# Causal zeros by GpSimd after the exponential, and mask scan, mask conversion and first loads at other places, in two attention stages

## What was changed

- In `att0` the by-key products lose their mask matmul. Instead GpSimd runs an affine select over the first 128 columns of `probs` of each diagonal step (four heads at once, 128 steps in all), setting zeros; `values` waits for it.
- By-query and by-key units are put out in groups for two by-key units: the by-query product first in each couple; the by-query mask matmuls of a group come together at its end.
- VectorE scans a mask piece after the turn of the second half of a quad, not of the first.
- GpSimd converts the next batch element's mask in pairs 9, 11, ... 23 of the 32 of a batch element, not 1, 3, ... 15.
- The first quad's first-half queries and keys are loaded alone, then its second-half queries, then mask, V and the second quad. Second-half queries have semaphores of their own.

```diff
-    LOADS = (NCH + 1) * ROWS // DH * 16
+    LOADS = 2 * ROWS // DH * 16
+    LATER_LOADS = ROWS // DH * 16
...
+            def load_qk(n):
+                load_q(n, 0, qk_loaded[n % RING])
+                load_k(n)
+                load_q(n, 1, later_loaded[n % RING])
...
-            load_qk(0)
             if not causal:
                 sp.dma_start(found[:, :], ...)
+            load_q(0, 0, qk_loaded[0])
+            load_k(0)
+            sp.wait_ge(qk_loaded[0], LOADS)
+            load_q(0, 1, later_loaded[0])
+            sp.wait_ge(later_loaded[0], LATER_LOADS)
+            if not causal:
                 load_mask(0)
+            load_v(0)
             load_qk(1)
-            load_v(0)
             put_maxima(0)
...
+            def clear(g):
+                if diagonal(g):
+                    pool.wait_ge(exps, HQ * (g + 1))
+                    nc.gpsimd.affine_select(out=probs[:, g % PROBS, :, 0:P], in_=probs[:, g % PROBS, :, 0:P],
+                                            compare_op=ALU.is_ge, fill=0.0, base=0, pattern=[[0, HQ], [1, P]],
+                                            channel_multiplier=-1).then_inc(cleared, 1)
+            clear(0)
+            clear(1)
             for pair in range(N // 2):
                 g = 2 * pair
+                for x in (g + 2, g + 3):
+                    if x < N:
+                        clear(x)
...
-                if not causal and b + 1 < B and x % 2 == 1 and x // 2 < KB:
-                    addends(b + 1, x // 2)
+                if not causal and b + 1 < B and x % 2 == 1 and 0 <= x - 9 < 2 * KB:
+                    addends(b + 1, (x - 9) // 2)
...
-                if scan is not None and order[i][1] == "turn" and half % NCH == 0 and 0 < half // NCH <= SCANS:
+                if scan is not None and order[i][1] == "turn" and half % NCH == 1 and 0 < half // NCH <= SCANS:
                     scan_masks(half // NCH - 1)
...
-                if causal and j * P >= hf * CH:
-                    last = add_mask(to[:, 0:P], above[:, :], identb[:, :])
...
+                if diagonal(g):
+                    pe.wait_ge(cleared, diagonals(g))
                 pe.wait_ge(exps, HQ * (g + 1))
...
-            def scores(u, masked):
-                by_key(u // HQ, u % HQ, masked)
-                for i in after[u]:
-                    by_query(i, masked)
+            def scores(us, masked):
+                units = [i for u in us for i in ahead[u]]
+                if any(order[i][1] == "turn" for i in units) or len(units) > SBANKS:
+                    groups = [([i], []) for i in units] + [([], us)]
+                else:
+                    groups = [(units, us)]
+                for units, us in groups:
+                    marked = [i for i in units if crosses(i)]
+                    plain = [i for i in units if marked and i > marked[0] and not crosses(i)]
+                    for x in range(max(len(units), len(us))):
+                        for i in units[x:x + 1]:
+                            by_query(i, masked, held=i in marked + plain)
+                        for u in us[x:x + 1]:
+                            by_key(u // HQ, u % HQ, masked)
+                    for i in marked:
+                        mask_query(i, 1 + len(plain) if i == marked[-1] else 1)
```

More of the change, by code:

```diff
@@ L509, in attend @@
         first += 1
-    after, at, cols = [], first, 0
+    ahead, at, cols = [], first, 0
     for u in range(HQ * N):
@@ L518, in attend @@
             at += 1
-        after.append(mine)
-    after[-1] += range(at, len(order))
+        ahead.append(mine)
+    assert at == len(order)
     for half in range(HALVES):
         u = HQ * (half // NCH * NP + first_of_half[half % NCH])
-        assert turn_at[half] < first + sum(map(len, after[:u]))
+        assert turn_at[half] < first + sum(map(len, ahead[:u + 1]))
     with ExitStack() as ctx:
@@ L556, in attend @@
         qk_loaded = m.sems("qk_loaded", RING)
+        later_loaded = m.sems("later_loaded", RING)
         v_loaded = m.sems("v_loaded", 2)
@@ L572, in attend @@
         added = m.sem("added")
+        cleared = m.sem("cleared")
         summed = m.sem("summed")
@@ L584, in ends_half, with diagonal, diagonals, crosses @@
             return g % NP in last_of_half
+        def diagonal(g):
+            hf, j = steps[g % NP][:2]
+            return causal and j * P >= hf * CH
+        def diagonals(g):
+            return sum(diagonal(x) for x in range(NP)) * (g // NP) + sum(diagonal(x) for x in range(g % NP + 1))
+        def crosses(i):
+            if not causal or order[i][1] == "turn":
+                return False
+            half, h, t, c, k0, w = order[i]
+            return k0 <= (half % NCH * HT + t) * P < k0 + w
         def starts_half(g):
@@ L590, in _, with load_q, load_k @@
         def _(sp):
-            def load_qk(n):
+            def load_q(n, hf, loaded):
                 rows = slice(n * HQ * DH, (n + 1) * HQ * DH)
                 for j, part in enumerate((0, 1, 0)):
[L594 to L597, removed]
+                    sp.dma_start(qs[j * DH:(j + 1) * DH, n % RING, hf, :, :].bitcast(FP32),
+                                 q[part][rows, hf * CH:(hf + 1) * CH].rearrange("(h d) n -> d h n", h=HQ)
+                                 ).then_inc(loaded, 16)
+            def load_k(n):
+                rows = slice(n * HQ * DH, (n + 1) * HQ * DH)
                 for j, part in enumerate((0, 0, 1)):
@@ L790, in add_mask, with by_query @@
                 return nc.tensor.matmul(to, left, right, start=False, stop=True, skip_group_check=True)
-            def by_query(i, masked):
+            def by_query(i, masked, held=False):
                 half, what = order[i][:2]
@@ L804, in by_query @@
                     pe.wait_ge(qk_loaded[n % RING], (n // RING + 1) * LOADS)
+                    if hf:
+                        pe.wait_ge(later_loaded[n % RING], (n // RING + 1) * LATER_LOADS)
                     if masked:
@@ L811, in by_query, with mask_query @@
                     last = add_mask(to[:, 0:w], identb[:, :], addend[:, n // QUADS % 2, row, k0:k0 + w])
-                if causal and k0 <= row * P < k0 + w:
-                    last = add_mask(to[:, row * P - k0:(row + 1) * P - k0], identb[:, :], above[:, :])
-                last.then_inc(s_ready, 1)
+                if not held:
+                    last.then_inc(s_ready, 1)
+            def mask_query(i, ready=1):
+                half, h, t, c, k0, w = order[i]
+                row = half % NCH * HT + t
+                add_mask(s_bank[:, i % SBANKS, row * P - k0:(row + 1) * P - k0], identb[:, :], above[:, :]
+                         ).then_inc(s_ready, ready)
             def by_key(g, h, masked):
@@ L856, in totals @@
                 last.then_inc(summed, 1)
-            def scores(u, masked):
-                by_key(u // HQ, u % HQ, masked)
-                for i in after[u]:
-                    by_query(i, masked)
+            def scores(us, masked):
[14 more added lines that the diff above has]
+                        mask_query(i, 1 + len(plain) if i == marked[-1] else 1)
             def program(masked):
                 for i in range(first):
-                    by_query(i, masked)
+                    by_query(i, masked, held=crosses(i))
+                    if crosses(i):
+                        mask_query(i)
                 pe.wait_ge(row_ready, 1)
-                for u in range(2 * HQ):
-                    scores(u, masked)
+                for u in range(0, 2 * HQ, 2):
+                    scores((u, u + 1), masked)
                 for pair in range(N // 2):
-                    for u in range(2 * HQ * (pair + 1), min(2 * HQ * (pair + 2), HQ * N)):
-                        scores(u, masked)
+                    for u in range(2 * HQ * (pair + 1), min(2 * HQ * (pair + 2), HQ * N), 2):
+                        scores((u, u + 1), masked)
                     values(2 * pair)
```

## The computation

```python
# layer 0: B=4, S=1024, 16 heads of 32
scores = jnp.einsum('bhqd,bhkd->bhqk', Q_, K_) / D_HEAD ** 0.5
causal = jnp.tril(jnp.ones((Sq, Sk), dtype=bool))
scores = jnp.where(causal, scores, jnp.float32(-1000000000.0))
sim = jax.nn.softmax(scores, axis=-1)
att = jnp.einsum('bhqk,bhkd->bhqd', sim, V_)
# ... + q, layer norm, gelu feed-forward ...
# layer 1: rotary q and k, same sizes
attn = jnp.einsum('bhnc,bhmc->bhnm', q, k) * SCALE
attn = jnp.where(attn_mask[:, None], -jnp.inf, attn)
attn = jax.nn.softmax(attn, axis=-1)
x = jnp.einsum('bhnm,bhmd->bhnd', attn, v)
```

## Baseline

| what | value |
|---|---|
| time, median of 3 | 3542.31 us |
| profiled execution: its own time, its span | 3543.01 us, 3541.4 us |
| `att0`: first by-query product, first by-key product | 513.8 us, about 530 us |
| `att0`: last matmul that adds the causal mask | 1286.5 us |
| `att0`, 600 to 700 us: TensorE busy, granted clock | 79.47 us, 0.83 |
| `att0`, 1100 to 1200 us: TensorE, VectorE, ScalarE, GpSimd busy; clock | 99.67, 62.56, 62.01, 43.39 us; 1.00 |
| `att0`: two successive issues of the maxima's DMA right after a quad's loads | 615.44 and 669.98 us |
| `att0`, 1010 to 1210 us: 512-wide exponentials (24 in a quad) | 120 |
| `att1`, 2700 to 2800 us: TensorE busy, granted clock | 86.32 us, 0.92 |
| `att1`, 3100 to 3200 us: TensorE busy, granted clock | 99.31 us, 1.00 |
| `att1`: first loads issued, maxima's first DMA issued | 2358.9, 2408.0 us |
| GpSimd: affine select 128x128, in the preparation of `att0` | 0.29 us |
| GpSimd: add of 128x512 and of 128x2048 | 1.28, 4.57 us |

### One profiled run, no edit

How to read it: one execution, slowest core, us unless ns; L and a number is a source line. 1 busy time by engine, 2 the same in 40 slices (tenths; PEclk the granted TensorE clock), 3 DMA queues, 4 the chain that set the end, 5 groups by cost and what they waited for, 6 DMA issues and landing times. The chain is left out here.

```text
span 3541.4 us, 44262 instructions
## 1 busy us (share of the span) xinstructions
PE 3033.7 (86%) x16224; PEld 1988.2 (56%) x16224; DVE 1912.2 (54%) x3013; ACT 1343.2 (38%) x2357; POOL 1483.2 (42%) x576
## 2 busy tenths in 40 slices
PE   4999979778899954999999995627997997999958
PEld 4888855444455523878888784423443443444426
DVE  6556555455466625444344444746675765676623
ACT  1212204445466632222222221213664664665621
POOL 3323222324344432212112124444865865766655
PEclk9999987888899986999999997867998998999979
DMA  5565563243344323111111114562242322424049
GB/s 199 182 226 185 198 178 89 71 105 85 81 97 117 84 72 107 42 49 48 42 36 48 42 48 130 168 174 66 52 93 60 83 65 61 93 52 93 16 153 298
DMA packets 237152, 362.21 MB, mean 102 GB/s; under 512 B 19761, under 2 KB 127794, under 8 KB 236978
## 3 DMA queue, kind: packets, MB, share of 16 engines
q1 hardware_dynamic: 207346, 273.76, 28.6%
q0 software_dynamic: 19904, 68.73, 6.2%
q10 hardware_dynamic: 9728, 17.31, 1.4%
HBM read 240.71 MB, written 118.49 MB: 101 GB/s over the span
## 5 line engine op out<-in xcount | busy, mean ns | idle before, releaser
L683 POOL TENSOR_TENSOR att_probs<-att_probs 128x2048 f32<-128x2048 f32 (+1 forms) x224 | 885.1, 3952 | 757.1 <-PE att_acc L842 755.5
L728 ACT ACTIVATE att_probs<-att_t_bank 128x512 f32<-128x512 f32 (+3 forms) x1792 | 885.5, 562 | 660.1 <-PE att_t_bank L824 456.0
L808 PE MATMUL att_s_bank<-att_ks,att_qs 96*128 96x512 f32 (+3 forms) x1792 | 773.8, 447 | 158.4 <-DVE att_row_max L759 79.7
L759 DVE TENSOR_REDUCE att_row_max<-att_s_bank 128x1 f32<-128x512 f32 (+3 forms) x1024 | 640.3, 634 | 467.1 <-PE att_s_bank L808 365.9
L824 PE MATMUL att_t_bank<-att_qs,att_ks 97*128 97x512 f32 (+3 forms) x1792 | 735.2, 418 | 4.8 <-DMA att_qs<-att_neg_max 2.6
L808 PEld LDWEIGHTS att_s_bank<-att_ks,att_qs 96*128 96x128 f32 x1792 | 369.0, 206 | 334.6 <-DVE att_row_max L759 167.0
L759 DVE TENSOR_REDUCE att_unit_max<-att_s_bank 128x1 f32<-128x512 f32 (+3 forms) x768 | 472.2, 615 | 137.4 <-PE att_s_bank L790 136.1
L824 PEld LDWEIGHTS att_t_bank<-att_qs,att_ks 97*128 97x128 f32 x1792 | 355.5, 199 | 221.9 <-issue 175.2
L842 PE MATMUL att_acc<-att_probs,att_vs 128*32 128x512 f32 (+3 forms) x3584 | 400.2, 565 | 0.0
L854 PE MATMUL att_total<-att_probs,att_ones 128*32 128x512 f32 (+1 forms) x1792 | 224.1, 573 | 67.3 <-POOL att_probs L683 67.3
L1186 DVE CAST ffn_g_hi<-ffn_gelu 128x512 fp32r<-128x512 f32 x128 | 85.2, 666 | 355.4 <-ACT ffn_gelu L1099 355.0
(11 more groups left out here) (143 smaller groups left out, 4251.0 us busy)
## 6 DMA issues: line engine op xcount, KB each, us to landing
scratch_v<-proj_full SPq DMA_DIRECT2D x64, 256.0 KB
att_qs<-scratch_q0h SPq DMA_DIRECT2D x64, 256.0 KB, 7.3
att_ks<-scratch_k0h SPq DMA_DIRECT2D x32, 512.0 KB, 12.6
att_vs<-scratch_v SPq DMA_DIRECT2D x32, 512.0 KB, 4.8
scratch_att<-att_att_sb ACTq DMA_DIRECT2D x64, 256.0 KB, 2.8
att_qs<-scratch_q1h SPq DMA_DIRECT2D x64, 256.0 KB, 7.3
att_ks<-scratch_k1h SPq DMA_DIRECT2D x32, 512.0 KB, 12.2
q_raw<-scratch_x POOLq DMA_DIRECT2D x10, 1024.0 KB, 9.7
```

The source lines that it names most:

```text
L683: nc.gpsimd.tensor_tensor(to, to, probs[:, (g + 1) % PROBS, :, 0:w2], ALU.add).then_inc(added, 1)
L728: nc.scalar.activation(probs[:, g % PROBS, h, 0:w], t_bank[:, u % TBANKS, 0:w], ACT.Exp, scale=SCALE).then_inc(exps, 1)
L759: nc.vector.tensor_reduce(to[:, half % 2, h * HT + t:h * HT + t + 1], s_bank[:, i % SBANKS, 0:w], AX.X, ALU.max).then_inc(s_free, 1)
L808: last = nc.tensor.matmul(to[:, 0:w], qs[0:ROWS, n % RING, hf, h, t * P:(t + 1) * P], ks[0:ROWS, n % RING, h, k0:k0 + w], start=True, stop ...
```

## Forecast, written ahead of the run

Both attention stages were taken as TensorE-bound where uninterrupted (99.7% and 99.3% busy). Savings of 95, 70, 40 and about 10 us sum to 215 us off the kernel, giving 3330 us, range 3290 to 3380, with chance 0.96 of faster.

## On the chip

New time over old: 0.9671, so faster.

The changed kernel takes 3426.7 us (median of 4, 3422.8 to 3433.11) beside 3543.94 us before in the same runs: a ratio of 0.9671, 95% interval 0.9651 to 0.9691. It is 117 us faster where 215 us were forecast, and lies above the range.

A forecast was written before the change was run, and what follows sets the result against it.

The forecast's parts named there:

- mask scan: First attention: seven VectorE waits for a mask piece, 14.5 us each with low clock, vanish when scanned later; 95 us taken.
- mask conversion: Second attention: TensorE's 65.0 us behind GpSimd's adds, delayed by mask bytes, vanish eight pairs later; 70 us with the clock.
- causal masks: First attention: 512 by-key masks off TensorE give 51 us, by-query runs perhaps 10; 40 us remain after waits for VectorE.
- first loads: Reordered first loads give about 10 us, nearly all in the second attention, where 32 by-query units start earlier.
- 40 us remain: First attention's causal masks: net gain of 40 us, after TensorE waits here and there for VectorE's 0.68 us maxima in bursts.
- the term for the waits: Causal masks: VectorE gets held units in bursts, TensorE waits here and there; 51 and perhaps 10 us shrink to 40.
- The rival named: GpSimd's 128 selects, before the add and V product, each hold TensorE 2.5 us: 320 us back, about 3650 us; slower 0.03.
- the estimate of 1 us: GpSimd, 43% busy, has room for 128 selects of about 1 us each.

## Review

### Why the prediction was wrong

The forecast was 215 us less in four terms: 95 for the mask scan, 70 for the mask conversion, 40 for the causal masks, 10 for the first loads.

**Moved scan, conversion and first loads: held.** With these three alone the kernel took 3376.9 us, 166.5 less than before, where the three terms give 175.
- Scan, 95 us forecast: the eight quads with a scan took 426.7 us before (564.51 to 991.20 us) and 332.8 in that kernel (568.37 to 901.20), so 94 us. The forecast had reckoned seven waits at 14.5 us each; there were eight, worth 11.7 us each. VectorE's scan itself stays, 1.22 us, and makes a quad 41.4 us where it is 40.3 without one. So the term came out by two errors that cancelled each other, the number of waits and their price, which is luck.
- Conversion and first loads, 80 us forecast: from the feed-forward network's first product to the last projection's that kernel needs 82.1 us less than the one before (1976.7 for 2058.8), the changed kernel 75.0 us less. TensorE's wait for GpSimd's adds fell from 65.0 to 5.5 us.
- First loads, 10 us forecast: in the second attention the first by-key product comes 40.4 us after the first load's issue, where 51.1 before (2353.4 less 2313.0; 2410.0 less 2358.9). In the first it comes 4.1 us later (37.0 for 32.9), since the maxima's small DMA stands behind the second quad's loads, which now start at 516.4 us and not at 501.3.

**The step that failed: "40 us remain" of the causal masks.** They cost 50 us instead (3426.7 against 3376.9): an error of 90 of the 98 us missed. The forecast's own sum was 51 us for the by-key masks and 10 for runs of by-query masks, less some 21 for waits for VectorE. Taking the by-key masks off TensorE was overpriced, but only by 14 us: with scores put out as before, selects kept and VectorE's combine left out, an undisturbed quad took 38.0 us, against 40.3 with the masks on TensorE, so 37 us over 16 quads, 0.07 us for a mask and not 0.10. What failed was the term for the waits: with 37 us gained and 50 lost on balance, what the new causal part cost was 87 us and not 21. In undisturbed quads TensorE had been 99.7% busy, with VectorE's maxima just hidden behind it. Shortening TensorE's program, and handing units over later, uncovered VectorE, and after many of the gaps the clock was low for a while. Of the 50 us, 46.6 lie in the first attention (the feed-forward network starts at 1331.7 us and not at 1285.1) and 7.1 in the second (1983.8 for 1976.7 us from there to the last projection); about 2 us come back in the last projection. The second has no causal mask, but takes the by-query product first too, and a quad of it takes 57.6 us for 57.1: a cost for which the forecast had no term.

**The main cause of the measured outcome.** The kernel is 117 us faster because the moved scan, conversion and loads gain 166.5 us by taking away long waits, of which the new causal part costs 50 us again. The main cause of this cost is that TensorE runs out of score banks behind VectorE in each quad of the first attention, and is then given less clock. In the changed kernel the waits at the end of a quad are 0.34, 0.62 and 0.20 us within 2.5 us, and the next 7 us have a clock of 0.76. That VectorE is the limit was shown by making it fast: with maxima over at most 256 columns of a unit the same kernel took 3384.6 us, 42 less, its undisturbed quads at a clock of 1.00. That is half of the 83 us between the changed kernel and the best one measured (3343.8 us, with ungrouped scores, selects, and no combine of the row maxima in the first attention). Two things feed it, and they don't add up:
- *Grouping with held units.* By-query products are put out first, and those that cross the diagonal are handed over only when the masks at the end of their group are added. They reach VectorE in bunches, and a group of three holds all banks until its end. With masks on TensorE and no selects it cost 79 us (3456.1 against 3376.9); with selects, 20 us (3426.7 against 3407.0).
- *GpSimd in VectorE's way.* The selects stand before GpSimd's adds and push one of them onto VectorE's combine of the row maxima (of the first and second 512 keys), which reads two operands from SBUF. In the kernel with ungrouped scores and selects this 128x16 combine took 2.07 us, where 0.17 without overlap and 0.60 before the change, and TensorE waited 1.48 us and had a clock of 0.52 for 6.8 us. Leaving the combine out took that kernel from 3407.0 to 3343.8 us. No run kept the combine and moved only GpSimd's work away from it there; that GpSimd stretches it is read from the timelines, in which it ended 0.02 to 0.05 us after a GpSimd instruction in the four kernels compared, and lasted 0.17 us in the grouped kernel without selects, where no add lay over it. The Trainium skill, "SBUF — State Buffer", section "Who interferes with whom", says that a VectorE instruction with two SBUF inputs contends with a GpSimd instruction that reads SBUF, and the page's section "Summary: rules for kernel authors" says that the second to issue blocks until the first has finished. These traces agree, with one thing more: the combine of 2.07 us sat through the add (to 1108.28 us) and also through the select behind it (to 1108.87).
  In the grouped kernel the combine takes 0.70 us, and leaving it out gave 1 us: there the bunches decide.

**The rival named** (each select holds a V product by 2.5 us, 3650 us) did not come: the selects took 0.64 us each, as the estimate of 1 us allowed, and the V products waited 1.5 us for them in all. The selects did cost time, but by way of VectorE.

**Left open.** With maxima over at most 256 columns the changed kernel is still 41 us above the ungrouped kernel without the combine. TensorE's waits for VectorE are 33.7 us there in 560 to 1180 us, against 9.8 in the other, so 24 of the 41 us are still waits for banks, those of 0.46 us behind held units among them; how the rest divides between the order of by-query before by-key (it added 0.5 us to a quad of the second attention, 57.6 for 57.1, where nothing is held), the weight loads' waits (57.0 against 49.7 us) and small stalls that no row shows was not told apart.

### What to carry to other kernels

A stage that is 99.7% busy on TensorE may have its next limit hidden directly behind it. Before taking a tenth of TensorE's matmuls away, set the next engine's rate against the shorter program in the densest stretch, not over the stage: here a 512-wide maximum of VectorE every 0.6 us (four in 2.47 us) against 0.47 us for a by-query and a by-key product without masks. Work moved to an idle GpSimd was paid here by VectorE where VectorE reads two SBUF operands, and a short operation on a chain of waits is the one to look at. With only three buffers, holding the hand-over of one is dear: with each unit masked and handed over at once the changed kernel took 3414.9 us and not 3426.7.

### What the runs showed of the hardware that was not expected

- A 128x16 operation of VectorE with two SBUF operands took 0.17, 0.60, 0.70, 0.95, 1.43 or 2.07 us, by how much of GpSimd's add or select was left when it came. VectorE's maxima out of PSUM were not stretched: 0.68 us beside GpSimd's adds as without.
- Gaps of TensorE far shorter than the 10 us ones cost clock too: after 1.48 and 0.28 us within 2.7 us it was 0.52 for 6.8 us, close to the lower of its two levels. In the kernel with short maxima, waits of 0.46, 0.20 and 0.35 us at the same place (1040 to 1044 us) were followed by 7 us at 1.00, so not every such gap costs clock.
- A matmul of 128x128 that adds a mask lasts 0.23 us in the trace, but 32 fewer of them shortened a quad by 2.3 us, 0.07 us each.
